# Twelve linear-attention layers on one core: head products in blocks of 32 instead of 64, exchanged between the halves of the channels, with one stretch of small tiles a step

**Profile.** How to read it: one execution, slowest core, us unless ns; L and a number is a source line. 1 busy time by engine, 2 the same in 40 slices (tenths; PEclk the granted TensorE clock), 3 DMA queues, 4 the chain that set the end, 5 groups by cost and what they waited for, 6 DMA issues and landing times. The chain is left out here.

```text
span 2315.5 us, 76185 instructions
## 1 busy us (share of the span) xinstructions
PE 1910.0 (82%) x29315; PEld 1196.3 (52%) x29316; DVE 1666.4 (72%) x3291; ACT 1069.0 (46%) x2250; POOL 838.4 (36%) x627
## 2 busy tenths in 40 slices
PE   5557776506999991499999999999999999999977
PEld 4435554405788880255554555455555545555545
DVE  7958777813545546688887888788878878887568
ACT  3347775303544532354454445445444545545444
POOL 4500000171000006455555455455545545555521
PEclk9979998758999995699999999999999999999979
DMA  3260001023322213200000000000000000000001
GB/s 116 75 277 1 0 0 42 0 94 118 103 89 80 82 46 106 63 2 24 2 25 25 3 24 2 25 2 24 2 25 2 25 25 2 24 3 1 2 10 47
DMA packets 41082, 93.77 MB, mean 40 GB/s; under 512 B 5981, under 2 KB 23649, under 8 KB 38819
## 3 DMA queue, kind: packets, MB, share of 16 engines
q1 hardware_dynamic: 35700, 77.45, 9.7%
q0 software_dynamic: 4736, 12.85, 1.6%
q10 hardware_dynamic: 432, 0.39, 0.1%
HBM read 58.76 MB, written 31.92 MB: 39 GB/s over the span
## 5 line engine op out<-in xcount | busy, mean ns | idle before, releaser
L1671 PE MATMUL ps_kv<-layer_w_pair,pair 128*128 128x512 f16 x2304 | 569.4, 384 | 11.5 <-PEq L1192 7.9
L1502 POOL TENSOR_TENSOR kv_pair<-kv,kv_pair 128x1024 f16<-128x1024 f32 x192 | 409.0, 2130 | 386.5 <-ACT kv_pair L1534 386.5
L1534 ACT ACTIVATE kv_pair<-kv 128x1024 f16<-128x1024 f32 x192 | 202.9, 1057 | 340.5 <-DVE kv L1597 340.5
L1506 POOL TENSOR_TENSOR outer_pair<-outer,outer_pair 128x512 f16<-128x512 f32 x192 | 234.2, 1220 | 225.9 <-ACT outer_pair L1540 225.9
L1671 PEld LDWEIGHTS ps_kv<-layer_w_pair,pair 128*128 (+1 forms) x2304 | 195.6, 98 | 218.0 <-DVE layer_w_pair L1370 8.3
L1597 DVE SCALAR_TENSOR_TENSOR kv<-ps_kv,kv_b 128x512 f32<-128x512 f32 x384 | 254.7, 681 | 61.4 <-PE ps_kv L1671 61.0
L127 PE MATMUL ps_q_or_x<-y_pair,layer_w_pair 128*128 128x392 f16 x1152 | 210.7, 333 | 25.5 <-DVE q_pair_g L1631 23.4
L1370 DVE SCALAR_TENSOR_TENSOR layer_w_pair<-layer_w_raw,layer_w_pair 128x256 f16<-128x256 f32 (+1 forms) x96 | 179.9, 1880 | 69.6 <-ACT layer_w_pair L1366 69.6
L127 PE MATMUL ps_q_or_x<-pair,layer_w_pair 128*128 (+1 forms) x1152 | 211.5, 332 | 0.0
L1715 PEld LDWEIGHTS ps_y_g<-q_pair_g,outer_pair 64*64 64x64 f16 x9216 | 162.0, 110 | 83.6 <-issue 83.6
L1540 ACT ACTIVATE outer_pair<-outer 128x512 f16<-128x512 f32 x192 | 119.2, 621 | 175.8 <-DVE outer L1604 174.9
(11 more groups left out here) (254 smaller groups left out, 3023.7 us busy)
## 6 DMA issues: line engine op xcount, KB each, us to landing
queue<-zeros SPq DMA_DIRECT2D x21, 512.0 KB, 5.8
patches<-in_patches_dram SPq DMA_DIRECT2D x25, 384.0 KB, 3.0
layer_w_raw<-in_qkv_w_dram SPq DMA_DIRECT2D x12, 768.0 KB, 4.2
expert_w_raw<-in_in_w_dram SPq DMA_DIRECT2D x8, 1024.0 KB, 5.0
expert_w_raw<-in_out_w_dram SPq DMA_DIRECT2D x8, 1024.0 KB, 7.4
x_tile<-queue SPq DMA_DIRECT2D x28, 256.0 KB, 2.7
answers<-y_tile SPq DMA_DIRECT2D x27, 256.0 KB, 2.1
answers<-zeros SPq DMA_DIRECT2D x8, 512.0 KB, 5.7
```

Of the source, the lines that this page charges most:

```text
L1502: pool.tensor_tensor(kv_pair[:, j, LO], kv[:, j], kv_pair[:, j, HI], ALU.subtract).then_inc(kv_split, 1)
L1506: pool.tensor_tensor(outer_pair[:, j, LO].rearrange("p i q m n -> p (i q m n)"), outer[:, j].rearrange("p i q m n -> p (i q m n)"), outer_ ...
L1534: act.activation(kv_pair[:, j, HI], kv[:, j], ACT.Copy).then_inc(kv_hi, 1)
L1671: mm = pe.matmul(ps_kv[:, p % 2, :], x, w_qkv[:, b, m, D:3 * D], start=(n == 0), stop=(n == len(terms) - 1))
```

**Old kernel.**

| | before |
|---|---|
| median of three runs | 2322.61 us (2320.25 to 2322.63) |
| profiled execution: its time, its span | 2317.68 us, 2315.5 us |
| TensorE (PE) busy over the span | 1910.0 us (82%) |
| VectorE (DVE) busy | 1666.4 us (72%) |
| ScalarE (ACT) busy | 1069.0 us (46%) |
| GpSimd (POOL) busy | 838.4 us (36%) |

**Reference program.**

```python
x = inputs_embeds
for i in range(N_LAYER):                      # 12
    qkv = x @ Wqkv[i].T + bqkv[i]
    q, k, v = jnp.split(qkv, 3, axis=-1)      # each to 16 heads of 16 channels
    att = jnp.einsum('bhqd,bhkd->bhqk', q, k) * scale
    y = jnp.einsum('bhqk,bhkd->bhqd', att, v)
    x = y @ Wproj[i].T + bproj[i] + x
```

**Patch.** Outer products are computed in blocks of 32 channels, in tiles of 49 rows by 32 columns (four column groups times two images), and applied in tiles of 32x32. For the second half of the channels (m = 1) the value blocks are turned by one against the key blocks, and the columns of the weights for queries and keys are turned on the host to fit, so that m = 0 and m = 1 use different tiles: eight in all. Both kinds of small matmul double in number to 192 a step; all of them stand in one stretch, applied ones first. The masked result of a step is one tensor of 512 elements per partition instead of two. The LO halves of the state and of the next layer's weights go from VectorE to GpSimd; the bias is added to the state by ScalarE (in place) instead of being summed beforehand; the pipeline has one more lag; some buffers are doubled; all chunks of a layer are unrolled.

```diff
+BLOCK = 32
+BLOCKS = P // BLOCK
+QUERIES = 4
-LAGS = 3
+LAGS = 4
...
-        kv_pair = sb("kv_pair", [P, BATCHES, 2, BATCH, 2 * D], F16)
+        kv_pair = sb("kv_pair", [P, 2, BATCHES, 2, BATCH, 2 * D], F16)
-        outer = sb("outer", [P, BATCHES, 2, BATCH, DC, HALF])
+        outer = sb("outer", [P, 2, CP, DC, BLOCK])
...
         # GpSimd, one step
+                def x_to_lo():
+                    chunk, back = last
+                    pool.wait_ge(x_hi, g - 3)
+                    half = [pair[:, a, :, chunk * CI:(chunk + 1) * CI, 0:TOK] for a in (HI, LO)]
+                    pool.tensor_tensor(half[LO], images(state[:, :, chunk * CT:(chunk + 1) * CT]), half[HI],
+                                       ALU.subtract).then_inc(x_split, 1)
...
+                if second:
+                    kv_to_lo(BATCHES * (g - 1) + 1, (c - 1) % 2, 1)
+                if last and goes_on(l, last[1]):
+                    x_to_lo()
                 if first:
+                    if not (isinstance(l, int) and l == LAYERS - 1):
+                        c0.piece_lo(pool, PIECES * (l + 1) + c + 1, 1 - s, c)
+                    kv_to_lo(BATCHES * g, c % 2, 0)
+                if second:
+                    outer_to_lo()
...
         # TensorE, one step
+                def apply():
+                    pe.wait_ge(q_split, g - 1)
+                    if known(g, 3):
+                        pe.wait_ge(y_split, g - 2)
+                    wait_apart(pe, outer_split, g - 1, passed)
+                    for at in range(CI):
+                        cols = slice(at * TOK, (at + 1) * TOK)
+                        for n, (x, y) in enumerate(((HI, HI), (HI, LO), (LO, HI))):
+                            for m in range(DC):
+                                for r in range(BLOCKS):
+                                    rows, to = block_at(r), block_at((r + m) % BLOCKS)
+                                    mm = pe.matmul(ps_y[to, m, cols], outer_pair[rows, x, at % 2, at // 2, m, :],
+                                                   q_pair[rows, (c - 2) % QUERIES, y, m, cols],
+                                                   start=(at == 0 and n == 0), stop=(n == 2), skip_group_check=True)
+                    mm.then_inc(applied, 1)
+
+                def outer_products():
+
+                    if known(g, 2):
+                        pe.wait_ge(outer_masked, g - 1)
+                    wait_apart(pe, kv_split, BATCHES * g, passed)
+                    for q in range(CP):
+                        j, jj = q // BATCH, q % BATCH
                         for m in range(DC):
                             for n, (x, y) in enumerate(((HI, HI), (HI, LO), (LO, HI))):
+                                for r in range(BLOCKS):
                                     for i in range(2):
                                         rows = slice(i * SLOT, i * SLOT + TOK)
+                                        k_at, v_at = m * P + r * BLOCK, D + m * P + (r + m) % BLOCKS * BLOCK
+                                        mm = pe.matmul(ps_o[block_at(r), i, q, m, :],
+                                                       kv_pair[rows, (c - 1) % 2, j, x, jj, k_at:k_at + BLOCK],
+                                                       kv_pair[rows, (c - 1) % 2, j, y, jj, v_at:v_at + BLOCK],
+                                                       start=(q == 0 and m == 0 and n == 0), stop=(n == 2), skip_group_check=True)
                     mm.then_inc(outer_summed, 1)
...
                 if first:
+                    queries()
                     keys_and_values(0)
-                if oldest:
-                    apply(1, 2)
-                if first:
                     keys_and_values(1)
-                    queries()
-                if older:
-                    outer_products(1)
+                if third:
+                    apply()
+                if second:
+                    outer_products()
                 if first:
                     keys_and_values(2)
-                if older:
-                    apply(0, 1)
+                if fourth:
+                    project()
                 if first:
                     keys_and_values(3)
-                if oldest:
-                    project()
```

More of the change, by code:

```diff
@@ L1361, in w_pieces, with piece_lo @@
     def w_pieces(s, half, n):
-        return c.w_pair[:, s, half, :].rearrange("p (a n) -> p a n", n=PIECE)[:, bass.ds(n, 1), :]
+        return c.w_pair[:, s, half, :].rearrange("p (a n) -> p a n", n=PIECE)[:, n:n + 1, :]
     def piece_hi(act, s, n):
[L1366 to L1371, removed]
+        raw = c.w_raw[:, n:n + 1, :]
+        act.activation(w_pieces(s, HI, n), raw, ACT.Copy, scale=WS)
+        act.activation(raw, raw, ACT.Copy, scale=WS).then_inc(c.w_hi, 1)
+    def piece_lo(eng, count, s, n):
+        eng.wait_ge(c.w_hi, count)
+        eng.tensor_tensor(w_pieces(s, LO, n), c.w_raw[:, n:n + 1, :], w_pieces(s, HI, n), ALU.subtract).then_inc(c.w_split, 1)
     c.load, c.piece_hi, c.piece_lo = load, piece_hi, piece_lo
@@ L1399, in vector @@
     def vector(dve):
[L1400 to L1404, removed]
         for n in range(PIECES):
@@ L1451, in layer @@
             def layer(l, s):
-                for c in range(LAGS + 1):
-                    step(CHUNKS * l + c, l, s, c, c % 2)
-                in_loop(eng, LAGS + 1, CHUNKS, lambda c, parity: step(CHUNKS * l + c, l, s, c, parity))
+                for c in range(CHUNKS):
+                    step(CHUNKS * l + c, l, s, c)
             layer(0, 0)
@@ L1461, in all_steps @@
             for c in range(LAGS):
-                step(CHUNKS * LAYERS + c, LAYERS, 0, c, c % 2)
+                step(CHUNKS * LAYERS + c, LAYERS, 0, c)
         def known(value, least):
@@ L1468, in has @@
         def has(l, c, back):
-            if isinstance(l, int) and l == 0 and isinstance(c, int) and c < back:
+            if isinstance(l, int) and l == 0 and c < back or isinstance(l, int) and l == LAYERS and c >= back:
                 return None
[L1472 to L1476, removed]
+            return (c - back + CHUNKS, 1) if c < back else (c - back, 0)
         def goes_on(l, back):
@@ L1483, in bias_of, with flat, block_at @@
             return table[:, bass.ds(l, 1), m:m + 1].rearrange("p a b -> p (a b)")
+        def flat(ap):
+            return ap.rearrange("p i q m n -> p (i q m n)")
+        def block_at(r):
+            return slice(r * BLOCK, (r + 1) * BLOCK)
         def images(ap):
-            return ap.rearrange("p (i t) -> p i t", t=TOK)
+            return ap.rearrange("p m (i t) -> p m i t", t=TOK)
         @block.sync
@@ L1495, in _, with step, kv_to_lo @@
             ahead.gpsimd(pool)
-            def step(g, l, s, c, parity):
-                first, older = has(l, c, 0), has(l, c, 1)
-                def kv_to_lo(b, j):
+            def step(g, l, s, c):
+                first, second, last = has(l, c, 0), has(l, c, 1), has(l, c, 4)
+                def kv_to_lo(b, parity, j):
                     pool.wait_ge(kv_hi, b + 1)
[L1502 to L1508, removed]
-                if older:
-                    kv_to_lo(BATCHES * (g - 1) + 1, 1)
-                    outer_to_lo(BATCHES * (g - 1), 0)
-                if first:
-                    kv_to_lo(BATCHES * g, 0)
-                if older:
-                    outer_to_lo(BATCHES * (g - 1) + 1, 1)
@@ new lines, in outer_to_lo @@
+                def outer_to_lo():
+                    pool.wait_ge(outer_hi, g)
+                    pool.tensor_tensor(flat(outer_pair[:, LO]), flat(outer[:, :]), flat(outer_pair[:, HI]),
+                                       ALU.subtract).then_inc(outer_split, 1)
+                if second:
+                    kv_to_lo(BATCHES * (g - 1) + 1, (c - 1) % 2, 1)
+                if last and goes_on(l, last[1]):
+                    x_to_lo()
+                if first:
+                    if not (isinstance(l, int) and l == LAYERS - 1):
+                        c0.piece_lo(pool, PIECES * (l + 1) + c + 1, 1 - s, c)
+                    kv_to_lo(BATCHES * g, c % 2, 0)
@@ L1525, in split_next_hi, with step, kv_to_hi @@
                 c0.piece_hi(act, 1 - s, c)
-            def step(g, l, s, c, parity):
-                first, older, oldest, eldest = has(l, c, 0), has(l, c, 1), has(l, c, 2), has(l, c, 3)
-                def kv_to_hi(b, j):
+            def step(g, l, s, c):
+                first, second, third, last = has(l, c, 0), has(l, c, 1), has(l, c, 2), has(l, c, 4)
+                def kv_to_hi(b, g_of, parity, j):
                     act.wait_ge(kv_copied, BATCH * b + BATCH)
[L1532 to L1547, removed]
@@ L1549, in x_to_hi @@
+                    if known(g_of, 2):
+                        act.wait_ge(outer_summed, g_of - 1)
+                    act.activation(kv_pair[:, parity, j, HI], kv[:, j], ACT.Copy).then_inc(kv_hi, 1)
                 def x_to_hi():
-                    chunk, back = eldest
```

(167 more changed lines are left out.)

78 lines of the change are left out of this document (24 added, 54 removed).

**Forecast.** TensorE, busy 290 of 300 us, was taken to bound the layers; 0.5 less 0.2, about 0.3 us a step, 30 us in all, gave 2300 us, weighted for the cheaper case to 2285 us (2200 to 2375, 8 times in 10).

**Outcome.** Run time went up by 27.6%.

The change makes the kernel slower by more than a quarter: 2960.9 us median (2956.66 to 2969.14, four runs) against 2322.62 us (2320.25 to 2323.09, four runs), a ratio of 1.2755 with a 95% interval of 1.2724 to 1.2787.

What follows compares the result with a forecast made beforehand.

Steps and rivals of the forecast that it cites:

- 0.5 us come back: Per step: four stretches becoming one return about 0.2 us, the wait and slack around the projection about 0.3.
- 0.2 us that 384 small matmuls cost more than 192: Small matmuls of a step: 3.0 us at about 7.8 ns each against 2.8 before, a loss of 0.2.
- The step that failed: Small matmuls: the rest is the price of one with its weight load, which no row shows for eight tiles.
- The price of a small matmul: In eight tiles, one small matmul with its weight load was expected at about 7.8 ns, 3.0 us a step.
- eight tiles might come near 5 ns: Small matmuls, if tiles work side by side: near 5 ns each, 1.9 us a step, a gain of 0.9.
- starting the instructions as the limit: Small matmuls on TensorE: starting instructions was expected to limit first, at about 7.8 ns each.
- The other side: Small matmuls: 10.6 ns already the starting rate, 4.1 us a step, kernel near 2400 us; slower by over 0.2%: chance 0.32.
- off the path: Work taken from VectorE does not bound; GpSimd, at 6.5 us a step, takes more but stays below the step.

**Why the prediction was wrong.**

The prediction was 2285 us (2200 to 2375), faster by about 0.3 us a step; it came out 2960.9 us. Its sum, for each of 96 steps: 0.5 us come back where small and large tiles change and around the projection, less 0.2 us that 384 small matmuls cost more than 192.

- **The main cause: TensorE runs out of instructions.** Blocks of 32 need 384 small matmuls a step instead of 192, each with its weight load, and the change puts all 768 instructions into one stretch of 3.5 us. In it TensorE stops once or twice, 128 small matmuls apart, for 2.4 us at the median, and goes on about 2.5 us after a packet of 16.4 KB has begun to move on the instruction queue: 4.85 us a step of 20.0 us. Blocks of 64 with all the rest of the change took 2250.5 us, so 710 us hang on the halved blocks. The same blocks of 64 with every small matmul cut into two over half of its columns took 2993.5 us, so they hang on the count of instructions. With two of the three products left out, 128 small matmuls a step in the same tiles of 32, the stops were gone and the kernel took 2089.2 us. With the 384 spread over four stretches the stops fell to 1.6 us a step and the time to 2502.6 us.
- **The step that failed** is that, beyond the 0.5 us that come back, all the rest is the price of one small matmul with its weight load. This takes for granted that instructions are always at hand: the sum had no term for the rate at which they come, and that term measured 4.85 us a step. In the step that was read from the trace before, 96 instructions at a time, each time followed by 1.3 us or more of large matmuls, were never cut. But that trace held a sign: from 1100 to 2000 us TensorE stands four times for 3.4 us before outer products, 13.7 us in all, where the profile shows nothing that it waits for; each stop comes behind a jump of the loop over the layers, with packets on the instruction queues inside it.
- **A second cost follows from the first**: the clock. After most stretches the granted clock is 0.50, the level of 1.2 GHz, and the large matmuls behind run at that level until it rises again; from 1100 to 2000 us the mean is 0.80, so about 360 of the 900 us were at the low level. Per step, from 1100 to 2000 us, those of keys and values are busy 6.91 us (before 405.7 us over 68.4 steps, 5.93) and the projection 3.03 us (before 2.16): 1.85 us a step. The queries, which come later, are unchanged at 2.20.
- **The price of a small matmul was mis-sized**: 7.8 ns was said, for which no row stood, and 192 in 1.74 us are 9.06 ns. The term, said to be 3.0 us, is 3.5 us for 384 without stops; as busy time, with the ends of the pieces that the stops make, it is 3.72 us a step against 3.06. That eight tiles might come near 5 ns was wrong: with four tiles of 64x64 and 25 columns 192 matmuls also take 1.74 us, and in tiles of 32 the price is the same at both levels of the clock (119 in 1.09 us at a granted 0.50, 128 in 1.19 us at 1.00). Both speak for starting the instructions as the limit, as was argued; against whole matmuls of 49 columns in four tiles, 9.9 ns (96 in 0.95 us), eight tiles gain under 1 ns on each and need twice as many.
- **The other side was named with the wrong mechanism**: that the 10.6 ns of four tiles would already be the rate of starting, with 2400 us for the kernel. The rate is 9 ns, and by itself about a draw: 0.7 us more for the small matmuls against the 0.5 us that was to return.
- **The part that was right**: that one stretch and less slack return about 0.5 us a step. With blocks of 64, a step that has no stop takes 11.20 us (1516.45 to 1527.65) against 12.76, 1.56 less. Of these, 0.92 are the small matmuls themselves (1.86 us for 192 instead of 2.78: above all, the applied ones cost 9.9 ns each in four tiles, before 18.3 in two), a gain that needs no halved blocks; 0.64 are the rest. GpSimd, at 114 of 300 us, and VectorE, at 96, are indeed off the path.

The sum per step from 1100 to 2000 us, where the step goes from 13.16 us (900 us over 68.4 steps) to 19.95: stops +4.85 less 0.2 of before, clock +1.85, small matmuls +0.66, the projection's wait -0.27: 6.9 us, against 6.8 measured. The parts overlap a little, since busy times of groups that follow each other overlap at their ends.

That the packets on the instruction queue are TensorE's is not stated in the trace, but the counts on the pages bear it out. From the change to blocks of 64, TensorE's matmuls and loads go from 95495 to 58631, by 144 x 256, and the packets from 349 to 205, by 144; with two of three products left out they go to 46343, by 192 x 256, and the packets to 157, by 192. What stays open is whether the same 384 small matmuls would lose as much if the chunks stood in a loop, as they did before.

**What to carry to other kernels.**

Count TensorE's instructions, not only its columns: a matmul with its load is two, and they came in lots of 256. A long run of small matmuls uses up what is at hand (here stops came after 151 to 265 small ones) and then goes on at 128 per 3.85 us at the median; 12 large matmuls between hold the engine for 2 us with 24 instructions. Spreading the small ones helps only as far as the whole step asks for fewer lots than arrive in its time. Halving a block doubles the instructions, so it pays only while neither their arrival nor starting them is the limit: here four tiles of 64x64 at 9.9 ns (96 in 0.95 us) were already near the 9 ns that more tiles could not beat.

**What the runs showed of the hardware.**

- Within a stretch of the changed kernel TensorE stopped 127 or 128 small matmuls after the stop before, and of the 90 stops from 1100 to 2000 us eight in ten lasted 2.0 to 2.8 us (median 2.36). In eight of ten the packet of 16.4 KB began to move between 0.45 us before the stop and 0.52 us after its start, and from there 2.2 to 3.2 us passed to the next matmul (median 2.5). The Trainium skill, "Runtime: NRT & Kernel Launch", section "Instruction fetch mechanics", says that instructions are refilled in blocks of 16 KiB, 256 at a time; the trace agrees, with 128 matmuls and their loads between stops. It also says that crossing a block is mostly hidden; here a crossing within the stretch cost 2.4 us at the median, so the measurement decides against that for this case. And it says that TensorE's instruction memory holds 2048 instructions; here the engine ran dry after at most 265 small matmuls of a stretch, 530 instructions, but in the kernel before it executed 1177 to 1411 instructions without a packet, so more than 530 can be kept. That the fetch ran too little ahead, rather than that the memory is small, fits both and is not shown.
- A small matmul with its load costs 9.06 ns with eight tiles of 32x32 and 49 columns, and with four tiles of 64x64 and 25 columns (192 in 1.74 us both times). The Trainium skill, "TensorE: Matmul & The Clock Gate", section "Measured speedup vs the span model", gives about 4 ns for each further tile of a pack; here each further small matmul, which has a load of its own, took more than twice that, 4.5 ns for each of its two instructions.
- Not every stop lowers the clock: with blocks of 64 the group of six matmuls of keys and values behind a stop of 2.04 us took 1.30 us from start to start at a granted clock of 1.00, and behind one of 1.77 us 2.54 us at 0.50. What decides between the two is left open.
